# Graph 0's front on one core: adjacency transfers into idle buffers, later weight loads, the MLP in other banks, norms in quarters, and new orders of work

**Profiler page.** One profiled execution on the slowest core, in us unless ns is written; L12 is line 12 of the kernel. 1 busy time (PEld: TensorE's weight loads), 2 busy tenths in 40 slices (PEclk: granted clock), 3 DMA queues, 4 the chain that ended last, 5 costly groups with the idle time before them and its releaser, 6 DMA issues.

```text
span 1247.1 us, 17052 instructions
## 1 busy us (share of the span) xinstructions
PE 1153.7 (93%) x5626; PEld 829.6 (67%) x5626; DVE 867.6 (70%) x1995; ACT 690.8 (55%) x1256; POOL 506.7 (41%) x502
## 2 busy tenths in 40 slices
PE   2566799999999999999999999999999999998996
PEld 1444666777767776777777776677677776675554
DVE  3655567858787777857887677858787677865444
ACT  3342656557564756647564756647564756644433
POOL 1042236523473236623473236532473236532332
PEclk9877899999999999999999999999999999998999
DMA  6510322005200241005200241005210241000000
GB/s 186 202 34 18 102 87 83 2 17 169 86 34 1 88 134 65 20 1 186 85 34 2 81 139 52 34 1 173 95 38 1 69 135 34 2 1 18 1 1 18
DMA packets 39926, 78.73 MB, mean 63 GB/s; under 512 B 4640, under 2 KB 23072, under 8 KB 39840
## 3 DMA queue, kind: packets, MB, share of 16 engines
q1 hardware_dynamic: 36352, 75.54, 19.1%
q10 hardware_dynamic: 3488, 2.10, 0.6%
HBM read 73.44 MB, written 4.19 MB: 62 GB/s over the span
## 4 chain that ended last, share of the span: by engine, by line
PE 80%; DVE 9%; ACT 5%; issue 3%; ACTq 1%; POOL 1%; DMA 1%; DVEq 0%
PE bank L573 19%; PE bank L448 18%; PE bank L450 17%; PE bank L449 17%; PE bank L454 6%; DVE stats L837 1%; ACT ca L701 1%; DVE gn_lo L977 1%; ACTq L657 1%; PE bank L464 1%; DVE edges L877 1%; DVE adjT_lo L882 1%; ACT gru_work L785 1%; DMA adj_cols<-in_adjT_dram 1%; DVE mseps L899 1%
## 5 line engine op out<-in xcount | busy, mean ns | idle before, releaser
L573 PE MATMUL bank<-edges,gn_hi 128*128 128x512 fp8e4 x640 | 244.7, 382 | 5.4 <-DVE gn_lo L977 5.4
L1059 POOL TENSOR_TENSOR gru_work<-gru_work,h 128x512 f32<-128x512 f32 x80 | 103.2, 1290 | 347.2 <-ACT gru_work L785 347.2
L573 PE MATMUL bank<-edges,gn_lo 128*128 128x512 fp8e4 x640 | 244.0, 381 | 0.0
L448 PE MATMUL bank<-adjT_hi,fn_hi 128*128 128x512 f32 x384 | 158.0, 412 | 14.8 <-DVE adjT_lo L882 8.6
L1032 POOL TENSOR_TENSOR rstd<-vareps,neghalf 128x4 f32<-128x4 f32 x80 | 95.7, 1197 | 178.5 <-DVE vareps L847 177.6
L450 PE MATMUL bank<-adjT_lo,fn_hi 128*128 128x512 f32 x384 | 153.0, 399 | 0.0
L449 PE MATMUL bank<-adjT_hi,fn_lo 128*128 128x512 f32 x384 | 153.0, 399 | 0.0
L573 PEld LDWEIGHTS bank<-edges,gn_hi 128*128 128x128 f16 x640 | 62.7, 98 | 87.8 <-issue 24.4
L1054 POOL TENSOR_TENSOR hid<-hid,sig_or_convT 128x512 f32<-128x512 f32 x64 | 85.8, 1342 | 75.7 <-ACT sig_or_convT L733 75.7
L448 PE MATMUL bank<-h_hi,w_hi 128*128 128x512 f32 x240 | 103.8, 432 | 6.5 <-DVE gn_lo L977 4.4
L1067 POOL TENSOR_TENSOR h_lo<-h,h_hi 128x512 fp32r<-128x512 f32 x80 | 105.9, 1324 | 6.7
(11 more groups left out here) (105 smaller groups left out, 2644.7 us busy)
## 6 DMA issues: line engine op xcount, KB each, us to landing
adj_rows<-in_adj_dram SPq DMA_DIRECT2D x64, 512.0 KB, 3.5
adj_cols<-in_adjT_dram SPq DMA_DIRECT2D x64, 512.0 KB, 3.6
xb<-in_x_dram SPq DMA_DIRECT2D x8, 512.0 KB, 5.3
out_dram<-xb SPq DMA_DIRECT2D x16, 256.0 KB, 2.4
gru_work<-in_W_dram ACTq DMA_DIRECT2D x2, 256.0 KB, 9.1
gru_work<-in_WlT_dram ACTq DMA_DIRECT2D x1, 320.0 KB, 8.6
b_b<-in_b_dram ACTq DMA_DIRECT2D x1, 256.0 KB, 8.7
rms_b<-in_rms_dram ACTq DMA_DIRECT2D x1, 256.0 KB, 5.8
```

The source lines that it names most:

```text
L448: pe.matmul(ps, wh, mh, start=start, stop=False)
L573: last = pe.matmul(P_S[c][:, :], piece[:, m, :], edges[:, g % 2, m, half(c)], start=(m == 0 and piece is gn_hi), stop=(m == KT - 1 and pie ...
L1059: pool.tensor_tensor(z_t[:, c, :], z_t[:, c, :], h[:, half(c)], ALU.mult).then_inc(old_part_done, 1)
```

**Starting point.**

| | us |
|---|---|
| median of 3 runs | 1247.57 |
| range | 1247.29 to 1250.33 |
| profiled execution | 1248.85 |
| its span in the trace | 1247.1 |
| PE busy in the first 22.00 us of it | 0.00 |

**Reference program.**

```python
h = relu(layernorm(x))                     # norm 0
x = x + (silu(rmsnorm((eps*h + adj @ h) @ W1 + b1) * rms) @ W2 + b2)      # MLP, 512 hidden
h = relu(layernorm(x))                     # norm 1
h2 = layernorm(h) * gamma + beta           # norm 2
x = x + h + relu((adj @ h2) @ W_rel + b_rel + h2 @ W_root)
h = relu(layernorm(x))                     # norm 3
x = x + adj @ (h @ W_l2) + b_l2
h = relu(layernorm(x))                     # norm 4
for l in range(5):
    m = A.T @ (h @ weight[l])              # A = (adj != 0)
    h = gru_cell(m, h, w_ih, w_hh, b_ih, b_hh)
x = x + h * mask
```

**Patch.** For graph 0 only (`f == 0`):
- Each of the 8 adjacency blocks goes to a buffer of its own, which nothing uses yet (`first_cols`), with a semaphore of its own.
- ScalarE issues epsilon, W1, W2, b1 and rms; the other 13 loads are issued by SyncE, behind the first half of x. The weights of the recurrence are split in separate steps (`weights 1` to `weights 6`), the folded ones one at a time through bank 4.
- The MLP's first product rotates over banks 0 to 2, the second uses bank 3, the transposed hidden tiles two banks in turn; tiles 4 to 7 of `hid` lie in `gru_work`, and every second pair of transposed tiles lies in `s_hi`, `s_lo`.
- Norms, and the splits behind them, run in quarters of two tiles; norm 2 has statistics tiles of its own (for all graphs).

For all graphs x is loaded in halves, and the HEAD and ORDER lists of all five engines are new; in ORDER, the power of norm 4 and the turn of h0 move across the boundary between two graphs ("late" is like "gru", but isn't done for graph 0, for which HEAD does it).

```diff
+        first_cols = [adj_rows[:, :], adj_cols[:, 0, :], adj_cols[:, 1, :],
+                      hid[:, 0:2, :].rearrange("p a n -> p (a n)"),
+                      hid[:, 2:4, :].rearrange("p a n -> p (a n)"), sig_or_convT[:, :],
+                      ca[:, :, :].rearrange("p t d -> p (t d)"), h[:, :]]
...
+        def per_part(f):
+            return 2 if f == 0 else TC
+        def part_tiles(f, c):
+            return range(c * per_part(f), (c + 1) * per_part(f))
+        def part(f, c):
+            return slice(c * per_part(f), (c + 1) * per_part(f))
+        def parts(f, half_c):
+            return TC // per_part(f) * (half_c + 1)
...
-        SET = (0, 1, 1, 1, 2)
+        SET = (0, 1, 3, 1, 2)
...
-        M_BANK = (2, 0, 2, 0, 2, 0, 0, 2)
-        P_BANK = (2, 0, 2, 0)
+        def mlp1_bank(f, t):
+            return bank[t % 3] if f == 0 else P_F[(2, 0, 2, 0, 2, 0, 0, 2)[t]]
+        def hidT_bank(f, t):
+            return P_F[1 + t % 2] if f == 0 else P_F[1]
+        def mlp2_bank(f, v):
+            return bank[3] if f == 0 else P_F[(2, 0, 2, 0)[v]]
+        def mlpT_bank(f):
+            return P_F[0] if f == 0 else P_F[1]
+        def hid_tile(f, t):
+            if f == 0 and t >= 4:
+                return gru_work[:, (t - 4) // NC, (t - 4) % NC, :]
+            return hid[:, t % 4, :]
+        def hidT(f, v):
+            return (s_hi, s_lo) if f == 0 and v % 2 else (y_hi, y_lo)
...
             def load_cols(f, m):
-                sp.wait_ge(adj_lo_done, nth(adj_lo_done, f, m - 1))
-                sp.dma_start(adj_cols[:, m % 2, :], adjT[f, m * P:(m + 1) * P, :]
-                             ).then_inc(cols_in[m % 2], 16)
+                src = adjT[f, m * P:(m + 1) * P, :]
+                if f == 0:
+                    sp.dma_start(first_cols[m], src).then_inc(first_in[m], 16)
+                else:
+                    sp.wait_ge(adj_lo_done, nth(adj_lo_done, f, m - 1))
+                    sp.dma_start(adj_cols[:, m % 2, :], src).then_inc(cols_in[m % 2], 16)
...
             def gather(f, layer, c, quarter):
-                if quarter % 2 == 0:
+                if f == 0:
+                    pe.wait_ge(fn_lo_done, 4 * layer + quarter + 1)
+                elif quarter % 2 == 0:
...
-            def fold_weights(f):
-                pe.wait_ge(w_loaded, N_WLOADS)
-                for l in range(L):
-                    pe.matmul(bank[l][:, 0:G3], raw[:, R_L + l * D:R_L + (l + 1) * D],
-                              raw[:, R_IH:R_IH + G3], start=True, stop=True).then_inc(fold_done, 1)
+            def fold_weights(f, l):
+                if l == 0:
+                    pe.wait_ge(other_w_in, N_OTHER)
+                else:
+                    pe.wait_ge(w_lo_done, l + 2)
+                pe.matmul(bank[4][:, 0:G3], raw[:, R_L + l * D:R_L + (l + 1) * D],
+                          raw[:, R_IH:R_IH + G3], start=True, stop=True).then_inc(fold_done, 1)
```

The start of two of the new lists (SyncE's HEAD, TensorE's HEAD):

```diff
 SP_HEAD = [
-    "front rows 0, front x, front cols 0, front cols 1, front cols 2, front rows 1, next x",
-    "front cols 3, front cols 4, front rows 2, front cols 5, front rows 3, front cols 6",
+    "front x 0, front weights, front cols 0, front cols 1, front x 1, front cols 2, front cols 3",
+    "front cols 4, front cols 5, front cols 6, front cols 7, front rows 0, next x 0, next x 1",
...
 PE_HEAD = [
-    "front eps 0, front fold, front gather 0 0 0, front gather 0 0 1, front eps 1",
+    "front eps 0, front fold 0, front fold 1, front fold 2, front gather 0 0 0",
...
```

More of the change, by code:

```diff
@@ L17 @@
 HSCALE = 1024.0
-AHEAD = {"last": -1, "gru": 0, "front": 1, "next": 2}
+AHEAD = {"last": -1, "gru": 0, "late": 0, "front": 1, "next": 2}
 SP_HEAD = [
-    "front rows 0, front x, front cols 0, front cols 1, front cols 2, front rows 1, next x",
-    "front cols 3, front cols 4, front rows 2, front cols 5, front rows 3, front cols 6",
-    "front cols 7, front rows 4, next cols 0, front rows 5, front rows 6, next cols 1",
-    "front rows 7, next rows 0, next rows 1, next cols 2, next cols 3, next cols 4, next cols 5",
+    "front x 0, front weights, front cols 0, front cols 1, front x 1, front cols 2, front cols 3",
+    "front cols 4, front cols 5, front cols 6, front cols 7, front rows 0, next x 0, next x 1",
+    "next cols 0, next cols 1, front rows 1, front rows 2, front rows 3, front rows 4",
+    "front rows 5, front rows 6, front rows 7, next rows 0, next rows 1, next rows 2, next rows 3",
+    "next rows 4, next cols 2, next cols 3, next cols 4, next cols 5, next cols 6",
@@ L27 @@
 ]
 SP_ORDER = [
-    "front cols 6, front rows 2, front cols 7, last store 0, last store 1, gru mask, front rows 3",
-    "next x, front rows 4, front rows 5, front rows 6, front rows 7, next cols 0, next rows 0",
-    "next cols 1, next cols 2, next cols 3, next rows 1, next cols 4, next cols 5",
+    "front cols 7, last store 1, gru mask, front rows 5, next cols 0, next x 0, next x 1",
+    "next cols 1, front rows 6, front rows 7, next rows 0, next rows 1, next rows 2, next cols 2",
+    "next cols 3, next cols 4, next cols 5, next rows 3, gru store 0, next cols 6, next rows 4",
@@ L49 @@
-    "next gather 0 0 0, next gather 0 0 1, next eps 1, next gather 0 1 0, next gather 0 1 1",
-    "front h0T 0, next gather 0 0 2, front agg 0 0 0",
+    "front eps 0, front fold 0, front fold 1, front fold 2, front gather 0 0 0",
[3 rows of a table added]
+    "front fold 4, front mlp1 7, front hidT 0, front hidT 1, front hidT 2, front hidT 3",
+    "front mlp2 0, front hidT 4, front mlpT 0, front hidT 5, front mlp2 1, front hidT 6",
+    "front mlpT 1, front hidT 7, front mlp2 2, front mlpT 2, front mlp2 3, front mlpT 3",
[8 rows of a table added]
@@ L88 @@
-    "front square 5, front hidT 3, front sigmoid 4, front sigmoid 5, front square 6",
-    "front square 7, front mlp2 1, front hidT 4, front hidT 5, front sigmoid 6, front sigmoid 7",
[3 rows of a table removed]
[L93 to L96, removed]
+    "front weights 0, front norm 0 0, front input 0 0, front norm 0 1, front input 0 1",
@@ new lines @@
+    "front weights 1, front adj 0, front weights 2, front adj 1, front weights 3, front adj 2",
+    "front adj 3, front weights 4, front norm 0 2, front adj 4, front input 0 2, front adj 5",
+    "front norm 0 3, front adj 6, front input 0 3, front adj 7, front gather 0 0",
+    "front gather 0 1, front weights 5, front square 0, front square 1, front square 2",
+    "front square 3, front weights 6, front sigmoid 0, front sigmoid 1, front square 4",
+    "front square 5, front hidT 0, front square 6, front hidT 1, front square 7, front sigmoid 2",
@@ new lines @@
+    "front sigmoid 3, front sigmoid 4, front sigmoid 5, front mlp2 0, front hidT 2, front hidT 3",
+    "front sigmoid 6, front sigmoid 7, front mlp2 1, front hidT 4, front hidT 5, front norm 1 0",
[4 rows of a table added]
+    "front norm 3 2, next norm 0 0, front input 2 2, front norm 3 3, front input 2 3, next adj 0",
+    "next adj 1, next input 0 0, next norm 0 1, front gather 2 0, front gather 2 1",
+    "next input 0 1, next adj 2, front conv 2 0, next adj 3, front conv 2 1, next adj 4",
+    "next adj 5, front norm 4 0, front norm 4 1, front h0n 0, front h0T 0, front norm 4 2",
@@ L97 @@
+    "front norm 4 3, front h0n 1, front h0T 1",
 ]
 ACT_ORDER = [
[8 rows of a table removed]
-    "front sigmoid 5, front square 7, gru agg 2 0, front hidT 5, front sigmoid 6, gru agg 2 1",
[6 rows of a table removed]
-    "front norm 3 1, next norm 0 0, front input 2 1, next input 0 0, next adj 0, front gather 2 0",
-    "next adj 1, next norm 0 1, front gather 2 1, gru agg 4 0, next input 0 1, front conv 2 0",
-    "gru agg 4 1, gru r 4 0, next adj 2, front conv 2 1, gru z 4 0, gru 1-z 4 0, gru n 4 0",
-    "next adj 3, gru r 4 1, gru z 4 1, next adj 4, gru 1-z 4 1, next adj 5, gru n 4 1",
@@ L119 @@
-    "front norm 4 0, front h0n 0",
[3 rows of a table added]
+    "front square 1, front square 2, front square 3, gru hT 0 1, front sigmoid 0, front sigmoid 1",
+    "gru agg 1 0, front hidT 0, gru agg 1 1, front sigmoid 2, front sigmoid 3, front hidT 1",
[3 rows of a table added]
+    "front hidT 4, front sigmoid 6, front sigmoid 7, gru hT 1 1, front hidT 5, front mlp2 2",
[8 rows of a table added]
+    "next norm 0 1, front gather 2 0, front gather 2 1, next input 0 1, next adj 2",
+    "front conv 2 0, gru r 4 1, next adj 3, front conv 2 1, gru z 4 1, gru 1-z 4 1, next adj 4",
@@ L120 @@
+    "gru n 4 1, next adj 5, front norm 4 0, front h0n 0",
 ]
 DVE_HEAD = [
[L123 to L127 removed]
@@ L128 @@
-    "front edge 5, front msq 0, front mlp1 2, front rms 0, front rms 1, front weights 5",
-    "front gather 0 1, front mlp1 3, front msq 1, next var 0 1, front edge 6, front hidT 0",
-    "front rms 2, front hidT 1, front mlp1 4, front mlp1 5, front rms 3, front hidT 2",
-    "front msq 2, front hidT 3, front rms 4, front rms 5, front edge 7, front mlp1 6",
```

(184 more changed lines are left out.)

272 lines of the change are left out of this document (134 added, 138 removed), and 144 rows, old and new, of tables (ACT_HEAD, ACT_ORDER, DVE_HEAD, DVE_ORDER).

**After the run.** Change in run time: -2.3%.

| | before | after |
|---|---|---|
| median, us | 1248.58 (4 runs) | 1219.93 (4 runs, 1218.04 to 1220.42) |
| profiled execution's span, us | 1247.1 | 1218.3 |
| PE busy, us | 1153.7 | 1152.3 |

The ratio of after to before is 0.9767, with a 95% interval of 0.9749 to 0.9785: 28.7 us less. PE does the same work, so what went is its idle time: 1247.1 - 1153.7 = 93.4 us before, 1218.3 - 1152.3 = 66.0 us after.

What follows compares the result with a forecast made beforehand. PE was taken to bound the steady part but idle 65 us at the start; gains of 8, 10, 5 and 2 us sum to 25, less 1 for smaller instructions, giving 1223 us, 8 times in 10 between 1210 and 1236.

Steps and rivals of the forecast that it cites:

- The place: Whole kernel: almost all gain where PE isn't the bound, 65 us idle at the start; nothing in steady part or end.
- Start and first gather, 8 us: Graph 0's start: fewer ScalarE load issues move the gather up 4 us; with idle buffers it ends 8 us earlier in all.
- The MLP, 10 us: Graph 0's MLP: more banks, hid tiles and a second hidT pair halve 20.4 us of PE idle time, 10 us.
- The norms, 5 and 2 us: Last MLP add to second gather: quarters overlap half of 10.1 us, 5 us; the two later norms give 2 us.
- The strongest way to the other side: Steady part: new order makes PE wait 4 us in each of seven graphs, giving 1252 us; slower had chance 0.05.
- 1 us for smaller instructions: VectorE and GpSimd: smaller, more numerous instructions take 1 us from the gain.

Runs made afterwards that it cites:

- all four parts undone: Changed kernel with two alternating buffers, all loads issued by ScalarE, norms in halves and MLP in three banks, new lists kept: 1248.17 us, ratio 0.9992.
- three banks: Changed kernel with graph 0's MLP using only the front's three banks, TensorE's order of transposes and second product adapted: 1226.04 us, ratio 0.9815.
- the six kernels with parts undone: Changed kernel minus buffers (1226.78 us), later loads (1229.25), both (1230.22), quartered norms (1233.52), MLP banks (1226.04), or all of these (1248.17).

**Why the prediction was right, and where its terms were off.**

The prediction was 1223 us with a range of 1210 to 1236; 1219.93 us were measured. It forecast 24 us of gain, 28.7 us came. The main cause of the outcome: graph 0's front, where PE stood idle for want of input, became 24.6 us shorter, and of the 28.7 us about 12.7 came from the norms in quarters, 9.1 from the idle buffers and the weight loads taken off ScalarE (together), and 6.0 from the additional PSUM banks of the MLP; each number is what came back when that part alone was undone, and with all of them undone, under the new orders, the kernel took 0.9992 of its time before (0.9983 to 1.0002). The mechanism was right; that the sum came within 5 us is partly luck, since the MLP's term was 4 us too large and the norms' 5.7 us too small.

- **The place: right.** It said that the steady part has nothing to gain and graph 0's front 65 us of idle PE time. The recurrence of graph 0 starts 24.6 us earlier, and the whole span is 28.8 us shorter. It put the end at nothing; there, behind the last recurrence, 1.0 us was gained. That a graph takes "about 123 us" was wrong: the stretch that it read was cut out of a longer period, 141.6 us by the ends of the recurrences. The sum doesn't use it.
- **Start and first gather, 8 us: right in size, but not as two separate terms.** It added 4 us for the earlier start and 4 us for the transfers. In the trace the gather starts 7.3 us earlier and ends 18.1 us earlier; in the kernel's time, undone together they gave back 9.1 us, undone alone the buffers 6.1 us and the loads 8.9 us. So they aren't separate gains. With the loads on ScalarE, issuing eight column transfers at the start in place of two moved ScalarE's first activation from 11.73 to 16.88 us and the landing of the last weights from 16.8 to 22.9 us; with the loads on SyncE but two buffers, the gather starts as early (22.41 us), and then PE waits 3.0 us for norm 0's last quarter, which on ScalarE lies behind a column block that landed late. That the first gather ended 18.1 us earlier and not 8 is for the larger part due to the new orders: with all four parts undone it still ended 10.7 us earlier. With the four parts undone that surplus gained nothing: at the end of the second gather the kernel was level with the one before.
- **The MLP, 10 us: too much, 6.0 measured.** It halved PE's idle time of 20.4 us between 60 and 100 us. But 5.7 us of these lie behind the MLP's end at 94.33 us, in the wait that the norms' term counts as well; inside the MLP PE was idle for 16.9 us before and for 15.0 us after. The largest wait after the change is for GpSimd, which multiplies the hidden tiles by their sigmoid (line waited for, us in total, times, longest), 6.7 us before:

```profile
PE bank L535 <- POOL hid L1179: 5.8, 3, 3.3
```

  Another 7.8 us in four waits are for VectorE, which is busy for 32.0 of the stretch's 39.7 us, with edges and norms that lay elsewhere before. What the banks took away are waits of the transposes for VectorE to empty the one bank: 10.2 us with three banks, 4.1 us after the change. A comparison of the two traces alone would have given the banks nothing.
- **The norms, 5 and 2 us: the term that was mis-sized most, 12.7 us measured.** It priced the stretch between the last MLP add and the second gather, 10.1 us, as half overlapped. In fact all but 0.1 us of it went: the first quarter of the gather's input is ready at 74.0 us, before the MLP ends at 76.4 us. Quarters alone didn't do this. With halves under the new orders PE waits 4.5 us at the start of the second gather and 4.3 us in its middle, where the kernel before waited 9.5 us at the start and nothing in the middle; with quarters 0.2 us are left in the middle. The third gather waited 3.9 us at its start in the kernel before and with halves, and waits 2.6 us with quarters. What the term left out altogether is norm 0: in halves it lets the first gather start 3.3 us later.
- **The strongest way to the other side, a slower steady order at 1252 us: didn't come.** From the end of graph 0's recurrence to that of graph 7's it takes 939.99 us, 942.06 before. That isn't clearly a gain either: the six kernels with parts undone have the same steady order and take 939.4 to 942.6 us there.
- **1 us for smaller instructions:** nothing contradicts it, and nothing isolates it.

A check of the sum after the fact: the three parts undone one by one give 9.1 + 12.7 + 6.0 = 27.8 us, and all of them undone in one kernel 28.1 us. The intervals of the parts are 2 to 3 us wide to each side, so that it closes so well is partly luck. What the additional hidden tiles are worth, no run shows: they stayed in all of them.

**What to carry to other kernels.**

Where work fills and drains a pipeline once, price the wait of every consumer, at its start and in its middle, before that of its producers: splitting the norms in quarters removed two such waits of over 4 us nearly whole and shortened two more, and was worth more (12.7 us) than the faster transfers and the earlier start together (9.1 us). An earlier place in a list may only move a wait: halves computed earlier took 5 us from the gather's start and put 4.3 us into its middle. Two remedies for the same wait (earlier issue, more buffers) aren't added; undo them alone and together. And a stage that is as long as before may still have become faster, if other work has moved into it: compare each engine's busy time in the stage, not only its length.

**What the runs showed of the hardware.**

- **Issuing a load can take much longer behind many transfers of another queue.** With all small loads on ScalarE and eight column transfers (4 MB) issued by SyncE in the first 6.7 us, six of them still on their way, issuing W_l took 3.52 us. With two column transfers issued ahead, both already landed, it took 0.46 us, and all of ScalarE's issues were done 5.1 us sooner. The two issues in the timeline of ScalarE, first behind eight, then behind two (start, length, what):

```profile
12.03 3.52 ACTq L754 DMA_DIRECT2D gru_work<-in_WlT_dram  x1
```

```profile
9.95 0.46 ACTq L753 DMA_DIRECT2D gru_work<-in_WlT_dram  x1
```

  In the kernel before, one such issue, of b1 at 6.94 us, took 3.18 us. How many transfers it takes isn't shown: with two column transfers the issues at the same time took 0.45 us, with a column block and most of ScalarE's own loads still on their way. ScalarE does nothing else meanwhile in these traces, so an engine that has work to start on is better kept from issuing behind a burst from another queue. The Trainium skill's page "DMA: Bandwidth & Descriptors", section "Issuing engines are not separate DMA queues", says that starting transfers on several engines saves only the time of the sequencer that starts them, since all run on the same 16 DMA engines. These runs agree on the sharing (W_l took 10.85 us to land behind eight column transfers and 6.86 us behind two), but here the sequencer's time wasn't small: moving 13 issues to SyncE let ScalarE begin its first activation at 6.94 instead of 16.88 us.
- **The same matmuls kept TensorE busy longer where the granted clock was lower.** For the 116 groups of matmuls in the MLP's stretch PE was busy for 28.39 us at a granted clock of 0.69 (all four parts undone), for 27.01 us at 0.71 (three banks) and for 24.71 us at 0.76 (the changed kernel). The granted clock is a mean over two levels, 2.4 and 1.2 GHz: the same matmul of 512 columns takes 0.43 us in the chain at the start of the second gather and 0.23 us at the end of the first. Over the whole program, with 5626 instructions each, PE was busy for 1158.6 us with all four parts undone and for 1152.3 us in the changed kernel, so 6.3 of the 28.4 us between their spans are busy time and not idle time. A fuller stretch didn't always get the higher clock: in the kernel before the MLP had 0.83 with PE busy for 57% of it, in the changed kernel 0.76 with 62%.
